# Cross-attention block in fp32: where xn and the turned x begin within 64 bytes of SBUF

## The edit

Two tiles of 8 floats (32 bytes in each partition) are declared and never used. The first stands ahead of `xn`, so `xn`, `xT_hi` and `xT_lo` begin 32 bytes later; the second stands behind `xT_lo`, so `cT` and all that follows it begin 64 bytes later. Counted from the first tile, with sizes rounded up to 32 bytes, xn and the xT tiles began at a multiple of 64 and now begin 32 past one, where m_hi, o_hi, f_hi, cn, mixed, acT_hi and yT_hi begin in both kernels.

```diff
@@ -129,9 +129,11 @@
         mean_rstd = sb("mean_rstd", [P, 2, 8])
         rstd = sb("rstd", [P, RING, 8])
         offset = sb("offset", [P, RING, 8])
+        sb("space0", [P, 8])
         xn = sb("xn", [P, 2, 2, DT])
         xT_hi = [sb(f"xT_hi{s}", [P, KT, 2 * P], F32R) for s in range(2)]
         xT_lo = [sb(f"xT_lo{s}", [P, KT, 2 * P], F32R) for s in range(2)]
+        sb("space1", [P, 8])
         cT = sb("cT", [P, 2, 2, 2, P])
         uT = sb("uT", [P, 2, 2, 2, P])
         neg_max = sb("neg_max", [P, 2, 4])
```

## What the kernel has to compute

```python
def _ln(x, g, b):
    mu = jnp.mean(x, axis=-1, keepdims=True)
    var = jnp.var(x, axis=-1, keepdims=True)
    return (x - mu) * jax.lax.rsqrt(var + EPS) * g + b

def _cma(x1, x2, ln1_g, ln1_b, ln2_g, ln2_b, Wq, bq, Wk, bk, Wv, bv, Wo, bo):
    scale = Wq.shape[1] ** (-0.5)
    x1n, x2n = _ln(x1, ln1_g, ln1_b), _ln(x2, ln2_g, ln2_b)
    q, k, v = x1n @ Wq + bq, x2n @ Wk + bk, x2n @ Wv + bv
    attn = jax.nn.softmax(jnp.einsum('bqe,bke->bqk', q, k) * scale, axis=-1)
    return jnp.einsum('bqk,bke->bqe', attn, v) @ Wo + bo

output = _cma(text, audio, ...) + _cma(text, video, ...) + text
residual = output
return _ln(output, ln_g, ln_b) @ fc_W + fc_b + residual
```

## Baseline

| | |
|---|---|
| time, median of 3 runs | 262.44 us (262.28 to 263.31) |
| the profiled execution, its own time | 262.48 us |
| its span | 260.7 us |
| TensorE busy | 250.8 us (96%) |
| VectorE busy | 218.3 us (84%) |
| ScalarE busy | 201.2 us (77%) |
| GpSimd busy | 174.2 us (67%) |
| granted TensorE clock, mean | 1.00 |
| HBM read, written | 26.49 MB, 16.25 MB |
| chain that ended last | PE 83%, POOL 7%, DVE 4%, DMA 2% |

### One profiled run, no edit

How to read it: one execution, slowest core, us unless ns; L and a number is a source line. 1 busy time by engine, 2 the same in 40 slices (tenths; PEclk the granted TensorE clock), 3 DMA queues, 4 the chain that set the end, 5 groups by cost and what they waited for, 6 DMA issues and landing times.

```text
span 260.7 us, 6739 instructions
## 1 busy us (share of the span) xinstructions
PE 250.8 (96%) x2134; PEld 245.0 (94%) x2134; DVE 218.3 (84%) x415; ACT 201.2 (77%) x566; POOL 174.2 (67%) x359
## 2 busy tenths in 40 slices
PE   7699879999999999999999999999999999999995
PEld 7577879999999999999999999999999999999884
DVE  3576987888888999888888899988888889776784
ACT  3576788888888888988888888898888888887741
POOL 1598997677667767767766776777876776633240
PEclk9999999999999999999999999999999999999999
DMA  6975464566655566566655565556665543332104
GB/s 176 325 197 175 113 171 118 147 202 205 189 176 173 170 173 176 167 197 202 203 178 180 164 186 167 181 166 201 205 201 177 170 151 113 121 116 90 44 1 160
DMA packets 58501, 43.19 MB, mean 166 GB/s; under 512 B 4705, under 2 KB 54625, under 8 KB 58466
## 3 DMA queue, kind: packets, MB, share of 16 engines
q1 hardware_dynamic: 58466, 42.77, 54.5%
HBM read 26.49 MB, written 16.25 MB: 164 GB/s over the span
## 4 chain that ended last, share of the span: by engine, by line
PE 83%; POOL 7%; DVE 4%; DMA 2%; issue 1%; ACT 1%; SPq 1%; DVEq 0%; POOLq 0%
PE bank_s L898 10%; PE bank_ac L938 10%; PE bank_u L953 5%; PE bank_y L973 5%; PE bank_y L968 5%; PE bank_y L969 5%; PE bank_u L954 5%; PE bank_u L958 5%; PE bank_pT L829 5%; PE bank_xT L912 5%; PE bank_f L880 5%; PE bank_f L868 5%; PE bank_f L867 5%; PE bank_ac L850 5%; POOL cn L358 3%; POOL power L343 2%
## 5 line engine op out<-in xcount | busy, mean ns | idle before, releaser
L358 POOL TENSOR_SCALAR cn<-raw,rstd,offset 128x128 f32<-128x128 f32 x128 | 56.4, 459 | 3.2
L343 POOL TENSOR_TENSOR power<-var_eps,minus_half 128x8 f32<-128x8 f32 (+2 forms) x37 | 54.3, 1468 | 2.9
L366 POOL TENSOR_TENSOR attn<-exps,inv_sum 128x512 f32<-128x512 f32 x31 | 32.3, 1043 | 35.5 <-DVE inv_sum L620 35.5
L466 ACT ACTIVATE exps<-bank_s,neg_max 128x128 f32<-128x128 f32 x128 | 45.1, 373 | 1.0 <-DVE neg_max L604 1.0
L431 ACT ACTIVATE yT_hi<-bank_ac 128x512 fp32r<-128x512 f32 x28 | 16.7, 597 | 31.1 <-PE bank_ac L850 31.1
L453 ACT ACTIVATE xn<-x_ring,offset,rstd 128x256 f32<-128x256 f32 x64 | 35.1, 606 | 3.2 <-POOL offset L349 3.2
L480 ACT ACTIVATE yn<-y,offset,rstd 128x256 f32<-128x256 f32 x63 | 35.1, 622 | 2.3 <-POOL offset L349 2.3
L953 PE MATMUL bank_u<-xT_hi,m_hi 128*128 128x256 f32 x128 | 35.9, 303 | 0.0
L938 PE MATMUL bank_ac<-attnT,cn 128*128 128x128 f32 x256 | 34.0, 276 | 0.4 <-ACT attnT L441 0.4
L954 PE MATMUL bank_u<-xT_hi,m_lo 128*128 128x256 f32 x128 | 33.2, 281 | 0.0
L731 DVE TENSOR_TENSOR xT_lo<-bank_xT,xT_hi 128x512 fp32r<-128x512 f32 x32 | 22.1, 691 | 12.7 <-ACT xT_hi L436 12.6
(11 more groups left out here) (154 smaller groups left out, 705.2 us busy)
## 6 DMA issues: line engine op xcount, KB each, us to landing
x_ring<-in_x SPq DMA_DIRECT2D x32, 256.0 KB, 2.8
out<-result SPq DMA_DIRECT2D x31, 256.0 KB, 3.3
scratch<-turned SPq DMA_DIRECT2D x30, 256.0 KB, 2.1
mixed<-scratch SPq DMA_DIRECT2D x120, 64.0 KB, 2.8
raw<-in_ctx SPq DMA_DIRECT2D x32, 128.0 KB, 2.8
raw<-in_fside SPq DMA_DIRECT2D x32, 128.0 KB, 3.2
wq<-in_Wq SPq DMA_DIRECT2D x2, 256.0 KB, 3.1
wkv<-in_Wkv SPq DMA_DIRECT2D x2, 256.0 KB, 5.1
```

The costliest lines, as they stand in the source:

```text
L343: pool.tensor_tensor(power[:, w, cols], var_eps[:, w, cols], minus_half[:, cols], ALU.pow).then_inc(power_done, 1)
L358: last = pool.tensor_scalar(cn[:, p % CN_RING, a, b, :], raw[:, r, a, b, :], rstd[:, r, i:i + 1], offset[:, r, i:i + 1], ALU.mult, ALU.add)
L466: last = act.activation(exps[:, w, i, :], bank_s[:, i * P:(i + 1) * P], ACT.Exp, bias=neg_max[:, w, i:i + 1], accum_out=exp_sum[:, w, i:i ...
```

## Measured

Change in run time: +1.1%.

The changed kernel takes 265.11 us (median of 6 runs, 264.87 to 266.86) where the kernel before took 262.36 us in the same comparison: the ratio is 1.011, 95% interval 1.008 to 1.0141. It is slower by 2.7 us. The predicted 262.2 us, and the range up to 263.0 us, missed it.

The account below looks back on a forecast made before the run. The prediction took TensorE, busy 250.8 of 260.7 us, to bound the kernel. With 0 us removed, 0 us added and perhaps 0.2 us of drift, it forecast 262.2 us, in a range of 260.4 to 263.0 us.

Parts of the forecast that it names:

- What stands behind moves by 64 and keeps its place within 64 bytes: Tiles behind xT_lo: shifting them by 64 bytes was taken to change nothing, leaving only access rates at xn and xT.
- No instruction, shape or wait changes, and TensorE is the bound: Whole kernel: only tile start addresses change; TensorE is busy 250.8 of 260.7 us; 0 us removed, 0 us added.
- drift: Whole kernel: perhaps 0.2 us in the likeliest case's sum, giving 262.2 us.
- The writes of VectorE do not depend on the place: VectorE: writing xT_lo took 691 ns and yT_lo, already 32 past, 692 ns, so no rate difference.
- bank_y's halves differ at an unchanged address: bank_y's halves, 0.70 and 0.68 us: most of the 0.06 us bank_u to bank_f gap is other engines or waits.
- bank_f's faster matmuls at 32 past speak against a slower outcome: TensorE: slower needs worse reads at 32 past, but bank_f took 1.36 us; slower by over 0.5% had chance 0.07.
- The strongest case for faster: bank_u: xT streams at bank_f's rate, 32 pairs times 0.06 us, 260.5 us; faster by over 0.5% had chance 0.25.

## Review

### Why the prediction was wrong

**The main cause.** Nearly all the loss is in matmuls whose operands the change only pushed along. The two unused tiles together shift all that lies behind xT_lo by 64 bytes. That takes acT and yT, the stationary operands of bank_y and bank_f, from 96 to 32 bytes past a multiple of 128, onto the place of o and f, the moving operands that they meet. Moving only what lies behind xT_lo by 64 bytes gave 266.36 us, a ratio of 1.0143 (1.0115 to 1.0171), with bank_y at 1.44 and bank_f at 1.45 us a period. Moving xn and xT by 32, with acT and yT kept at 96, gave 263.20 us, 1.0029 (1.0015 to 1.0044). Moving o and f to the place of acT and yT, in the kernel before, gave 265.40 us, 1.0130 (1.0110 to 1.0150). With all other engines idle, 36 such matmuls one behind another settled at 120.0 ns each with both operands 32 past, and at 113.3 ns with the stationary operand 96 past and the moving one 32 past, both behind the same four fp32 matmuls.

**What stands behind moves by 64 and keeps its place within 64 bytes, so a gain or loss can come only from the rate at xn and xT.** This step failed. It took for granted, with no row to show it, that a shift of 64 bytes changes nothing. That shift carried nearly the whole loss: bank_y and bank_f went from 1.38 and 1.36 to 1.42 and 1.42 us a period in the changed kernel, and bank_u, with the tiles that the change names, from 1.42 to 1.43 us.

**No instruction, shape or wait changes, and TensorE is the bound.** This held: 6739 instructions before and after, TensorE busy 96% and 97% of the span. Because its matmuls follow each other on the chain without a gap, a longer step is paid in full: 0.11 us a period, some 3 us in all by the steps, and the launch became 2.7 us longer. The 0.2 us that the sum took off for drift stood on no row; the kernel before took 262.36 us in the comparison and 262.44 us before it.

**The writes of VectorE do not depend on the place.** This held too: writing xT_lo took 691 ns at 0 and at 32 past.

**bank_y's halves differ at an unchanged address (0.70 and 0.68 us), so most of the gap between bank_u and bank_f comes from the other engines or from waits.** The observation was right and the reading wrong. The slower first half of bank_y was the stream still settling after bank_u: its matmuls stepped by 114 to 122 ns at first and by 113 to 114 ns from the sixth on, and so through bank_f. The gap also needs no other engine: with all of them idle, a stream at bank_u's places (stationary 32, moving 0 past a multiple of 128) settled at 119.8 ns and one at bank_f's (96 and 32) at 113.3 ns. The Trainium skill, in "SBUF — State Buffer", section "SBUF: two separate sides", says that PE never waits on another engine for SBUF; the streams with the other engines idle agree in so far as their rates differed with no engine to wait for. The Trainium skill also says, in "TensorE: Matmul & The Clock Gate", section "Step-by-step: what each phase is for", that loading the next weights takes no read bandwidth from the running matmul. Whoever concludes from this that the place of the weights can't matter to the step is put right by the measurement: with the moving operand at 32 past, the stream settled at 120.0 ns with the weights at 32 past and at 113.3 ns with them at 96. Whether the two reads share bandwidth in this, no run shows.

**bank_f's faster matmuls at 32 past speak against a slower outcome.** This gave slower a chance of only 0.07. It credited the moving operand's place with a speed that belongs to the pair of operands. bank_f had its moving tile at 32 past and its stationary tile at 96 past; the change left the first and moved the second.

**The strongest case for faster: with xT 32 past, bank_u falls from 1.42 us to bank_f's 1.36 us.** It did not come. With xT 32 past, bank_u took 1.43 us, and with xT 64 past, in the other 64-byte half from m, 1.41 us. bank_u comes straight behind fp32 matmuls, and none of the layouts tried brought it below 1.41 us.

**What stays open.** The places of the two operands within 128 bytes do not by themselves set the rate. With xT moved by 64 and acT, yT, o and f at their places of before, bank_y and bank_f still took 1.41 and 1.42 us, and the kernel 264.23 us. With xT moved by 32, they ran fast in every second period only. With both operands 32 past, bank_f ran at 118.6 ns a matmul in the changed kernel and at 120.0 ns with only the tiles behind xT_lo moved. What in the hardware couples the two operands, and what decides into which pattern a stream settles, no run here shows. The fast pattern was only seen with the stationary operand 96 and the moving one 32 past; the reverse, stationary 32 and moving 96 past, settled at 117.8 ns, and gave 265.14 us in the kernel before and 265.15 us in the changed one. Whether another reach of addresses, such as 256 bytes, matters was not isolated.

### What to carry to other kernels

Where TensorE has no gaps, compare the step from one matmul to the next between groups of the same shape, and look up where both operands begin; a padding tile that keeps every 64-byte alignment can still move every later tile against the ones it is multiplied with. Pad so that what lies behind keeps its place to 128 bytes at least (this alone does not save the time: moving xn and xT by 64 with the rest at its places still cost 0.7%), and measure the padding ahead of the tile and behind it separately. A group that is slow need not hold the cause: what runs ahead of it can decide at which rate it settles, so judge layouts by the whole run of matmuls.

### What the runs showed of the hardware that was not expected

Back-to-back fp32r matmuls of 256 columns with a weight load each settled into repeating patterns, at a granted clock of 1.0, the higher of its two levels (2.4 GHz). With every other engine idle these were 113.3 ns a matmul, 116.6 to 117.8 ns, and 119.8 to 120.0 ns; a pattern of five with mean 118.6 ns was seen in the kernels alone. Once settled, a pattern lasted to the end of its stream, here up to 37 matmuls, and the same operands at the same places can hold two different ones: with the stationary one 96 and the moving one 32 past a multiple of 128, they ran at 113.3 ns behind fp32 matmuls and at 117.7 ns behind a stream at 120.0 ns. The fp32 matmuls of 128 columns show nothing of this: the eight instructions of four scores on bank_s took 0.89 us in the middle of the run in every layout, though uT moved by 64 bytes against mixed.
